# Adjacency counts folded two to an accumulator, with edge preparation under the key-value stage

### What does this kernel compute?

```python
ei = concatenate([edge_index, stack([self_idx, self_idx])], axis=1)
row, col = ei[0], ei[1]
h = einsum('nd,od->no', x, W) + b
deg = zeros((num_nodes,)).at[row].add(1.0)
deg_inv_sqrt = deg ** (-0.5)
norm = deg_inv_sqrt[row] * deg_inv_sqrt[col]
out = segment_sum(norm[:, None] * h[col], row, num_segments=num_nodes)
...
q, k, v = x @ W_q.T, x @ W_k.T, x @ W_v.T          # 16 heads of 64
kv = einsum('bshd,bshe->bhde', k, v)
mix = (einsum('bshd,bhde->bshe', q, kv) * scale).reshape(B, S, H * Dk) @ W_o.T
```

### Which lines change?

- Node j and node j + 640 share one column of the adjacency accumulator: a source in the upper half counts 4096, one in the lower half 1. The source one-hot is 640 wide and carries that weight, masked to the block's destinations, through a second operation. Two PSUM banks hold a block instead of three. ScalarE copies the sums out as integers, VectorE takes them apart (shift by 12, then subtract), and ScalarE writes the upper half.
- Edge loads, conversions, bounds and all destination one-hots (`col`, kept for the whole stage) are made in the key-value stage on VectorE, TensorE counting the chunks there with two matmuls.
- Adjacency blocks 0 and 1 stand ahead of the products with the output weights; blocks 7, 8 and 9 stand at the end, behind all rows of M. The feature weights are loaded and split there (low parts on GpSimd), and the first two feature tiles are loaded before the stage ends; the stage no longer waits for the last adjacency stores.
- If a block has more than 4094 edges, a branch at the end recounts everything unfolded; with these inputs it isn't taken.

The core of the diff:

```diff
+FOLD = N // 2
+STEP = 4096
+PIECES = ((0, 428), (428, 854), (854, 1280))
+FOLDED = ((0, 256), (256, 640))
...
+            def edge_blocks():
+                dve.wait_ge(edges_in, 32)
+                dve.wait_ge(iotas, 2)
+                dve.wait_ge(gram_mm, C)
+                nc.vector.tensor_copy(e_src[:, :], src_i[:, :])
+                nc.vector.memset(e_ones[:, :], 1.0)
+                nc.vector.tensor_copy(e_lanes[:, :], lanes_i[:, :])
+                nc.vector.tensor_copy(up[:, :], up_i[:, :])
+                link(nc.vector.tensor_copy(e_dst[:, :], dst_i[:, :]))
+                nc.vector.tensor_scalar(down[:, :], up[:, :], -1.0, NPAIR + 1.0, ALU.mult, ALU.add)
+                for b in range(NT + 1):
+                    i = nc.vector.tensor_scalar(at_least[:, b, :], e_dst[:, :], float(b * T), None, ALU.is_ge)
+                link(i)
+                link(nc.vector.tensor_tensor(inside[:, :, :], at_least[:, 0:NT, :], at_least[:, 1:NT + 1, :], ALU.subtract))
+                each = inside[:, :, :].rearrange("p b (k j) -> p b k j", j=2)
+                nc.vector.tensor_tensor(paired[:, :, :], each[:, :, :, 0], each[:, :, :, 1], ALU.add).then_inc(inside_ready, 1)
+
+            def edge_places():
+                link(nc.vector.tensor_scalar(e_place[:, :], e_dst[:, :], 0.0, None, ALU.max))
+                for n in range(1, NT):
+                    link(nc.vector.scalar_tensor_tensor(e_place[:, :], inside[:, n, :], -float(n * T), e_place[:, :], ALU.mult, ALU.add))
+
+            def edge_bounds():
+                dve.wait_ge(counted, 1)
+                row = lambda k: bank[4 + k][0:1, 0:NT // 2 * NPAIR].rearrange("p (b c) -> p b c", c=NPAIR)
+                for k in range(2):
+                    nc.vector.tensor_scalar(held[:, 5 * k:5 * k + 5, :], row(k), 1.0, None, ALU.min)
+                    i = nc.vector.tensor_reduce(total[:, 5 * k:5 * k + 5], row(k), AX, ALU.add)
+                link(i)
+                link(nc.vector.tensor_reduce(before[:, 0:1], total[:, :], AX, ALU.max))
+                link(nc.vector.tensor_scalar(scr["wide"][:, :], before[:, 0:1], float(STEP - 2), None, ALU.is_gt))
+                flat = lambda t: t[:, :].unsqueeze(1).to_broadcast([1, NT, NPAIR])
+                link(nc.vector.tensor_tensor(work[:, :, :], held[:, :, :], flat(up), ALU.mult))
+                link(nc.vector.tensor_reduce(last[:, :], work[:, :, :], AX, ALU.max))
+                link(nc.vector.tensor_tensor(work[:, :, :], held[:, :, :], flat(down), ALU.mult))
+                link(nc.vector.tensor_reduce(nearest[:, :], work[:, :, :], AX, ALU.max))
+                link(nc.vector.tensor_scalar(last[:, :], last[:, :], 1.0, None, ALU.max))
+                link(nc.vector.tensor_scalar(nearest[:, :], nearest[:, :], -1.0, float(NPAIR), ALU.mult, ALU.add))
+                link(nc.vector.tensor_scalar(before[:, :], last[:, :], -1.0, None, ALU.add))
+                link(nc.vector.tensor_tensor(nearest[:, :], nearest[:, :], before[:, :], ALU.min))
+                link(nc.vector.tensor_copy(bounds[:, 0, :], nearest[:, :]))
+                link(nc.vector.tensor_copy(bounds[:, 1, :], last[:, :]))
+
+            def columns(a, z):
+                for c in range(a, z):
+                    i = nc.vector.tensor_scalar(col[:, c // 2, c % 2, :], e_lanes[:, :], e_place[:, c:c + 1], None, ALU.is_equal)
+                link(i)
+
             for m in range(C):
                 t_low(m)
                 if m + 4 < C - 1:
                     mirror_low(m + 4)
                 if m:
                     add_kv(m - 1)
+                if m == 0:
+                    edge_blocks()
+                if m == 2:
+                    edge_places()
+                if m == 3:
+                    edge_bounds()
+                if m >= 4:
+                    columns((m - 4) * NCH // 4, (m - 3) * NCH // 4)
             add_kv(C - 1)
...
+                if m == 3:
+                    pe.wait_ge(inside_ready, 1)
+                    pe.wait_ge(turn_hi_done, C - 1)
+                    pe.wait_ge(turn_lo_done, C - 1)
+                    for k in range(2):
+                        i = pe.matmul(bank[4 + k][0:1, 0:NT // 2 * NPAIR], e_ones[:, :], paired[:, 5 * k:5 * k + 5, :].rearrange("p b c -> p (b c)"), start=True, stop=True)
+                    i.then_inc(counted, 1)
...
+        acc = [[ps(f"p2_acc{a}{b}", [P, HALF]) for b in range(2)] for a in range(2)]
+        pk = [pm, [ps(f"p2_k{h}", [P, HALF]) for h in range(2)]]
...
+        row = sb("p2_row", [EC, HOT, 2, FOLD], BF16)
+        self_row = sb("p2_self_row", [T, 2, FOLD], BF16)
+        whole = sb("p2_whole", [T, 2, FOLD], I32)
...
+            store_adjacency(0)
+            store_adjacency(1)
+            rows_of(0)
+            rows_of(1)
+            for c in range(2, C - 2):
+                store_adjacency(c)
+                rows_of(c)
+            store_adjacency(C - 2)
+            rows_of(C - 2)
+            sp.wait_ge(m_mm, 2 * C)
+            for c in range(C):
+                sp.dma_start(wg_raw[:, c, :], wg[c]).then_inc(g_in[c], 16)
             for b in range(2):
-                sp.wait_ge(stored[b], 16 * (NT // 2) + 1)
-                sp.wait_ge(m_out[b], 8 * C + 1)
+                load_tile(sp, scr["xT_hi_ring"][:, b, :].bitcast(F32), scr["xT_hi"], b, scr["x_first"][b])
+                load_tile(sp, scr["xT_lo_ring"][:, b, :].bitcast(F32), scr["xT_lo"], b, scr["x_first"][b])
+            rows_of(C - 1)
+            for n in range(C - 1, NT):
+                store_adjacency(n)
...
+            for c in range(2, C):
+                low(w_raw[:, c % 2, :], c % 2, q_hi_done, c + 1, q_lo_more)
+            for c in range(C):
+                pool.wait_ge(g_hi_done, c + 1)
+                nc.gpsimd.tensor_tensor(scr["matrix_lo"][:, c, :], wg_raw[:, c, :], scr["matrix_hi"][:, c, :].bitcast(F32), ALU.subtract).then_inc(g_lo_done, 1)
...
+            def counts(n):
+                act.wait_ge(acc_done, n + 1)
+                if n >= 2:
+                    act.wait_ge(low_done, n - 1)
+                for k, (a, z) in enumerate(FOLDED):
+                    i = nc.scalar.copy(whole[:, n % 2, a:z], acc[n % 2][k][:, 0:z - a])
+                i.then_inc(whole_done, 1)
+
+            def counts_high(n):
+                act.wait_ge(upper_done, n + 1)
+                if n >= 2:
+                    act.wait_ge(at_out[n - 2], 16)
+                nc.scalar.copy(hi[:, n % 2, FOLD:N], upper[:, :]).then_inc(high_done, 1)
...
+            counts(0)
+            counts(1)
+            counts_high(0)
+            counts_high(1)
...
+            rows_of(0)
+            rows_of(1)
+            for c in range(2, C - 2):
+                counts(c)
+                counts_high(c)
+                rows_of(c)
+            counts(C - 2)
+            counts_high(C - 2)
+            rows_of(C - 2)
+            rows_of(C - 1)
+            act.wait_ge(m_mm, 2 * C)
+            for c in range(4):
+                split(nc, act, None, wg_raw[:, c, :], scr["matrix_hi"][:, c, :], None, g_in[c], 16, g_hi_done, None, c)
+            counts(C - 1)
+            for c in range(4, C):
+                split(nc, act, None, wg_raw[:, c, :], scr["matrix_hi"][:, c, :], None, g_in[c], 16, g_hi_done, None, c)
+            counts_high(C - 1)
+            counts(C)
+            counts_high(C)
+            counts(C + 1)
+            counts_high(C + 1)
...
+            def decode(n):
+                dve.wait_ge(whole_done, n + 1)
+                if n:
+                    dve.wait_ge(high_done, n)
+                    dve.wait_ge(low_done, n)
+                nc.vector.tensor_scalar(upper[:, :], whole[:, n % 2, :], 12, None, ALU.logical_shift_right).then_inc(upper_done, 1)
+                dve.wait_ge(upper_done, n + 1)
+                if n >= 2:
+                    dve.wait_ge(at_out[n - 2], 16)
+                nc.vector.scalar_tensor_tensor(hi[:, n % 2, 0:FOLD], upper[:, :], -float(STEP), whole[:, n % 2, :], ALU.mult, ALU.add).then_inc(low_done, 1)
+
             with dve.register("p2_dve_taken") as taken:
                 dve.reg_mov(taken, 0)
-                src2, dst2 = (t[:, :].rearrange("p (k j) -> p k j", j=2) for t in (src, dst))
-                with dve.Fori(0, NT) as blk:
-                    lo_, hi_ = pairs(dve, blk)
-                    first_node = dve.snap(blk * T)
-
-                    dve.wait_ge(self_used, blk + 1)
-                    nc.vector.tensor_scalar(self_row[:, :], nodes[:, :], own[:, bass.ds(blk, 1)], None, ALU.is_equal).then_inc(self_ready, 1)
+                src2, masked2 = (t[:, :].rearrange("p (k j) -> p k j", j=2) for t in (src, masked))
+
+                def block_rows(n):
+                    lo_, hi_ = pairs(dve, n)
+                    if n >= 2:
+                        dve.wait_ge(acc_done, n - 1)
```

(239 more changed lines are left out.)

295 lines of the change are left out of this document (114 added, 181 removed).

### What did one profiled run look like?

The page is one execution under the profiler, slowest core; times in us unless marked ns, Lnnn a source line. Parts: engine busy times, 40 slices in busy tenths (PEclk is TensorE's granted clock), DMA queues, the critical chain, the costliest instruction groups (busy, mean ns, idle before and its releaser), DMA issues. The chain is left out here.

```text
span 1763.6 us, 24113 instructions
## 1 busy us (share of the span) xinstructions
PE 1644.2 (93%) x7847; PEld 1319.0 (75%) x7848; DVE 728.5 (41%) x1498; ACT 453.8 (26%) x872; POOL 250.2 (14%) x447
## 2 busy tenths in 40 slices
PE   6999868999599999899997899999999999999996
PEld 5878745666288788787776688888888888888885
DVE  8431287665432322455555414242332424142421
ACT  3231141111211110133333413232332323141411
POOL 3211121110000000000000112222222222222221
PEclk9999979999899999899999899999999999999998
DMA  7401032221543665622324435344352626253222
GB/s 295 158 31 41 24 123 63 78 77 54 177 143 127 229 215 167 216 96 105 112 72 191 179 59 156 96 151 110 69 184 63 198 60 195 54 163 84 60 52 59
DMA packets 77896, 210.96 MB, mean 120 GB/s; under 512 B 7033, under 2 KB 30329, under 8 KB 77841
## 3 DMA queue, kind: packets, MB, share of 16 engines
q1 hardware_dynamic: 63696, 160.88, 25.5%
q0 software_dynamic: 14144, 49.36, 12.6%
HBM read 152.76 MB, written 59.51 MB: 120 GB/s over the span
## 5 line engine op out<-in xcount | busy, mean ns | idle before, releaser
L1883 DVE TENSOR_TENSOR p_a<-p_sg,p_u 128x512 f32<-128x512 f32 x43 | 29.6, 689 | 342.4 <-PE p_u L117 342.4
L115 PE MATMUL p_y<-p_d_hi,p_aT_lo 128*128 128x512 f32 x364 | 147.3, 405 | 1.9 <-DVE p_aT_lo L1893 1.4
L115 PE MATMUL p_g<-p_gu_hi,p_xT_lo 128*128 128x512 f32 x344 | 140.4, 408 | 5.4 <-DVE p_gu_lo L1867 3.5
L117 PE MATMUL p_y<-p_d_hi,p_aT_hi 128*128 128x512 f32 x364 | 142.5, 391 | 0.0
L116 PE MATMUL p_y<-p_d_lo,p_aT_hi 128*128 128x512 f32 x364 | 142.3, 391 | 0.0
L117 PE MATMUL p_g<-p_gu_hi,p_xT_hi 128*128 128x512 f32 x344 | 135.2, 393 | 0.0
L116 PE MATMUL p_g<-p_gu_lo,p_xT_hi 128*128 128x512 f32 x344 | 134.8, 392 | 0.0
L117 PE MATMUL p_u<-p_gu_hi,p_xT_hi 128*128 128x512 f32 x344 | 134.0, 389 | 0.0
L115 PE MATMUL p_u<-p_gu_hi,p_xT_lo 128*128 128x512 f32 x344 | 133.9, 389 | 0.0
L116 PE MATMUL p_u<-p_gu_lo,p_xT_hi 128*128 128x512 f32 x344 | 133.8, 389 | 0.0
L77 ACT COPY spare<-spare 1x1 f32<-1x1 f32 x120 | 22.7, 189 | 374.6 <-PE p_g L117 163.9
(11 more groups left out here) (336 smaller groups left out, 3506.8 us busy)
## 6 DMA issues: line engine op xcount, KB each, us to landing
gu_raw<-in_gate_up SPq DMA_DIRECT2D x64, 512.0 KB, 6.1
d_raw<-in_down SPq DMA_DIRECT2D x32, 512.0 KB, 7.0
p_x<-in_x SPq DMA_DIRECT2D x20, 512.0 KB, 4.8
xT_hi_ring<-xT_hi SPq DMA_DIRECT2D x20, 512.0 KB, 4.3
xT_lo_ring<-xT_lo SPq DMA_DIRECT2D x20, 512.0 KB, 5.6
AT_hi<-p_hi SPq DMA_DIRECT2D x10, 640.0 KB, 3.7
p_deg_at<-AT_hi SPq DMA_DIRECT2D x10, 640.0 KB, 3.9
p_at_hi<-AT_hi SPq DMA_DIRECT2D x10, 640.0 KB, 4.7
```

The lines of the kernel that those rows point to most:

```text
L115: pe.matmul(out, lhs_lo, rhs_hi, start=start, stop=False)
L117: return pe.matmul(out, lhs_hi, rhs_hi, start=False, stop=stop)
L1883: nc.vector.tensor_tensor(a[:, :], sg[:, :], pu[:, :], ALU.mult).then_inc(a_done, 1)
```

### How long did it take before?

| | |
|---|---|
| time, median of 3 (lowest, highest) | 1767.65 us (1766.55, 1767.98) |
| profiled execution: time, span | 1765.35 us, 1763.6 us |
| mean granted TensorE clock | 0.972 |
| busy: TensorE matmul, VectorE, ScalarE, GpSimd | 1644.2, 728.5, 453.8, 250.2 us |

### What was expected?

The prediction took TensorE to set the end of the stage between key-value stage and features. Terms of -53, -10, -8, +10 and +12 us sum to -49 us, giving 1718 us, range 1697 to 1745.

### Faster or slower?

The edit saved 1.4% of the run time.

| | before | after |
|---|---|---|
| time, median (lowest, highest) | 1767.49 us (1766.55, 1767.98) | 1741.93 us (1740.73, 1743.19) |
| span of the profiled execution | 1763.6 us | 1741.4 us |
| mean granted TensorE clock | 0.972 | 0.967 |

The ratio is 0.9855, 95% interval 0.984 to 0.9871: 25.6 us faster, inside the range of 1697 to 1745 us but near its upper end, and half of the 49 us forecast.

A forecast was written before the change was run, and what follows sets the result against it.

The forecast's parts named there:

- the 49 us forecast: Whole kernel: sum of the predicted gains and losses, -49 us, giving 1718 us.
- A pass of TensorE: Stage between key-value stage and features: a pair of edge chunks falls from 1.45 us to 0.63 plus 0.2 us, -53 us.
- The old cost: Same stage before the change: 88 pairs at 1.45 us, 1.25 us matmul and 0.2 us loop, make 128 us.
- The forecast's own rows: Profile rows of the kernel before, cited by the prediction for its TensorE and VectorE times.
- VectorE's rows: Edge rows in the stage: shrink to 640 columns, about 420 ns each, 0.84 us a pair, level with TensorE.
- The last three blocks: End of the stage: blocks side by side at VectorE's pace, counts taken apart after each, +12 us.
- The idle time at the stage's start: First two blocks run where TensorE stands 6 us and then 3.7 us, -10 us.
- The wait before the first feature matmul: End of the stage: 14.8 us lose their loads and the store's landing, about -8 us.
- The column one-hots in the key-value stage: Last four passes there: 158 at 319 ns are 50 us; the last share delays the stage, +10 us.
- The rival: VectorE's rows may take 1.1 us, 194 us for 88 pairs, time about 1775 us; no own chance, slower overall 0.04.
- A chance of 0.93 for faster: Whole kernel: predicted chances 0.93 faster, 0.03 same, 0.04 slower.

### Why the forecast held in direction and was twice too large

- **The main cause.** The kernel went from 1767.5 to 1741.9 us because a pass of TensorE's loop over two edge chunks now holds four matmuls with 1280 columns and not six with 2560. The adjacency blocks 2 to 6, which stand between rows of M, fell from 10.97 to 8.25 us each, 13.6 us together. Halved columns without fewer matmuls give little: with the 1280 columns cut into six matmuls the block took 10.5 us and the kernel 1762.5 us, so that 20.6 of the 25.6 us were gone. With six matmuls of 428 columns the block took 10.7 to 10.8 us and the kernel 1760.4 us. Fewer matmuls at the old columns would, by an estimate from that last run, give little too: its passes follow each other at 1.08 us without a gap, as columns fill TensorE. The two limits lay nearly level in the old block, and the fold lowers both.
- **A pass of TensorE was put at 0.63 us of matmul and 0.2 us of loop, down from 1.45 us: wrong.** This is the step that failed. The matmul part was about right (five passes without a gap take 0.61 us each); the 0.2 us was not. That idle time in the old pass isn't a constant that is added to the columns: it is what was left of 1.45 us, the time from pass to pass that six matmuls of this loop take where there is a gap (1.45 us with 1280 columns too). With four it is 1.21 us, of which 0.43 us is now idle. From these two the pass costs an estimated 0.12 us for each matmul with its weight load, and 0.73 us besides. Nine passes at 1.21 in place of 1.45 us are 2.2 us, which is the step from 10.5 to 8.25 us a block.
- **The old cost was oversized too.** 88 pairs at 1.45 us made 128 us; but that pass stood in the last blocks, which have no rows of M ahead of them. Between rows of M a block of nine passes took 10.97 us, 1.2 us a pass. The forecast's own rows had the sum: 104.4 us busy and 4.5 us idle for all these matmuls, 109 us. By its own 0.83 us a pass (88 of which are 73 us, not the 75 it wrote) a block could win 3.5 us by an estimate, 35 us over ten blocks and not 53; a middle block won 2.7. The quick passes at a block's start are read as work issued ahead while TensorE is busy with a row of M. The profile doesn't record the issuing, but block 1, with no row of M ahead of it now, starts every pass 1.2 to 1.3 us after the last.
- **VectorE's rows were put at 420 ns: right where VectorE is alone, wrong at the end.** They take 445 ns in the middle of the stage. In the last blocks they take 2458 ns, one for each of GpSimd's subtractions of 2416 ns: the new place of the feature weights' split lies on top of VectorE's rows, and the forecast hadn't seen that. The trace of the kernel before had it to see: six of its column one-hots took 2.34 to 2.37 us, each beside a subtraction of GpSimd, where the median is 247 ns. With the subtractions moved to VectorE behind its rows, the rows took 444 ns beside the same weight load, blocks 7 to 9 fell from 42.1 to 31.4 us, and the kernel took 1734.9 us. The Trainium skill, page "SBUF — State Buffer", section "SBUF: two separate sides", says that VectorE in a two-port mode and GpSimd share a port pair that whichever starts first holds for its whole instruction while the other waits, and that a DMA can't slow an engine's access. The trace agrees in its times, with 2458 ns beside GpSimd and 444 ns beside a DMA share of 0.85; the ports themselves show in no trace here.
- **The last three blocks were put at 12 us of loss: 17 us.** Three blocks at the middle blocks' pace would take 24.8 us, and they took 42.1. GpSimd is 10.7 us of it. The other 6.6 us, left when GpSimd is idle there, go with passes at 1.2 us, from the first one on in blocks 8 and 9, with waits of about 1.2 us for ScalarE's count copies ahead of blocks 8 and 9, and with the clock that falls to 1.2 GHz in such gaps; they weren't told apart. Before the change these blocks took 39.4 us, so that the fold won nothing there.
- **The idle time at the stage's start was put at 10 us of gain: right in size, not wholly in kind.** Blocks 0 and 1 with the wait ahead of them fell by 3.9 us; the products behind them fell by 5.4 us, from 22.0 to 16.6. Before, the products were the first work after an idle stretch and ran at a mean granted clock of 0.67 and 0.86; now the adjacency blocks run at the low clock, and the products' first stretch has 1.00. Their longest wait for VectorE also fell, from 4.0 to 1.2 us.
- **The wait before the first feature matmul was to shrink by 8 us: 4.4,** from 14.8 to 10.4. The loads and the store's landing did leave it; the taking apart of the last block and the closing of the stage stayed.
- **The column one-hots in the key-value stage were to cost 10 us: about 3.** They take 206 ns of VectorE each (32.6 us for 158), not the 319 ns of the old ones, a mean that the six slow ones had raised. VectorE ends the stage 4.0 us later (222.57, was 218.56), and TensorE's first matmul of the next comes 3.1 us later (233.06, was 230.01).
- **The rival, rows of 1.1 us with two operations and two per-partition operands, didn't come:** 445 ns against 386 ns for the self row of the same width with one such operand.

That the time still came out 3 us inside the range is in part luck: the one-hots cost 7 us less than was feared, and without that it would have been about 1749 us, by an estimate. The direction is clear of noise. A chance of 0.93 for faster was too sure if faster is to mean by 2% or more, as 1.45% was gained.

That a pass with gaps follows the number of matmuls is shown; that the reason is their issue is read from the idle time that waits for nothing, and no run took the loop's register work or addresses away, so which part of the 0.73 us is what stays open.

### What carries over to other kernels?

Before halving the columns of a matmul in a loop with register addresses, compare the pass's start-to-start time where it has gaps with its columns' time: here columns took 1.08 of 1.45 us, so that halved columns in six matmuls won 0.2 to 0.5 us a block, and halved columns in four matmuls 2.7. Take the cost of a pass from the stretch where most passes stand, not from the last one: here a pass cost 1.2 us between rows of M and 1.45 us at the end. When work is moved to GpSimd, see what VectorE runs at that moment: here 19 us of GpSimd held up 10.7 us of the critical path, and moving it to VectorE itself made the kernel 7.1 us faster.

### What did the hardware show unexpectedly?

- One pass of TensorE's loop took 1.21 us with four matmuls and 1.45 us with six, at 214 as at 428 columns, where there was a gap between passes. The Trainium skill, page "TensorE: Matmul & The Clock Gate", section "Wait — 56ns, not 53.3ns?", gives about 62 ns for a matmul that the sequencer's own code handles; the estimate of 0.12 us here is for a matmul with its weight load, two instructions. No run here shows that it is that path.
- VectorE and GpSimd alternated one for one: eight subtractions of GpSimd took 19.05 us, nearly their undisturbed pace (about 2.35 us each where VectorE was idle beside them), and eight of VectorE's rows were stretched from 445 to about 2458 ns each.
